# Graph weight ahead of the edge sum, one sum buffer, combine and routing in pieces of five tiles

**Trace summary.** The page is one execution under the profiler, slowest core; times in us unless marked ns, Lnnn a source line. Parts: engine busy times, 40 slices in busy tenths (PEclk is TensorE's granted clock), DMA queues, the critical chain, the costliest instruction groups (busy, mean ns, idle before and its releaser), DMA issues.

```text
span 1469.6 us, 24883 instructions
## 1 busy us (share of the span) xinstructions
PE 1122.0 (76%) x5733; PEld 893.6 (61%) x5734; DVE 898.1 (61%) x2426; ACT 406.5 (28%) x1394; POOL 782.6 (53%) x758
## 2 busy tenths in 40 slices
PE   0496768367676777777777768971799999999994
PEld 0495545234343434556556537771699999999994
DVE  7765788656777676666766747888444444444441
ACT  0003556121111112223222205523233333333331
POOL 5002555477777777777777766800244444444431
PEclk9999788666878777987888968955799999999997
DMA  6000010133333333333333332379222222222223
GB/s 164 0 1 1 1 58 0 32 87 100 99 99 98 100 100 101 100 99 99 99 99 100 100 94 75 98 233 314 59 36 36 36 36 37 39 36 38 38 36 102
DMA packets 78776, 113.27 MB, mean 77 GB/s; under 512 B 27373, under 2 KB 60369, under 8 KB 78546
## 3 DMA queue, kind: packets, MB, share of 16 engines
q0 software_dynamic: 31872, 72.62, 20.1%
q1 hardware_dynamic: 46866, 40.22, 8.9%
HBM read 95.26 MB, written 20.74 MB: 79 GB/s over the span
## 4 chain that ended last, share of the span: by engine, by line
PE 50%; DVE 19%; POOL 10%; issue 9%; DMA 7%; DVEq 2%; ACT 2%; POOLq 1%; ACTq 0%; SPq 0%
PE ps L1074 14%; PE ps L1083 13%; POOL arena_w L1339 4%; PE ps L856 4%; PE ps L951 4%; DVE arena_b L381 3%; POOL arena_b L1339 3%; PE ps L977 3%; DVE arena_b L382 3%; PE ps L863 3%; DMA arena_w<-y_table,idx_g 3%; PE ps L883 2%; DMA arena_b<-y_table,idx_g 2%; PE ps L987 2%; DVE arena_b L541 2%
## 5 line engine op out<-in xcount | busy, mean ns | idle before, releaser
L1339 POOL DMA_INDIRECT arena_w<-y_table,idx_g x224 | 227.8, 1017 | 84.1 <-issue 38.4
L1339 POOL DMA_INDIRECT arena_b<-y_table,idx_g x216 | 219.2, 1015 | 65.8 <-issue 35.0
L1387 POOL DMA_INDIRECT x_rows<-arena_w,token_of x56 | 108.8, 1944 | 228.8 <-DVE arena_w L819 217.4
L541 DVE TENSOR_TENSOR arena_b<-arena_b,ps 128x256 f32 (+1 forms) x440 | 154.7, 418 | 106.1 <-PE ps L951 90.1
L1074 PEld LDWEIGHTS ps<-arena_w,arena_b 128*128 128x128 f32 x1792 | 210.8, 193 | 2.8
L1074 PE MATMUL ps<-arena_w,arena_b 128*128 128x128 f32 x1792 | 211.0, 276 | 0.0
L951 PE MATMUL ps<-arena_w 128*128 128x256 f32 x448 | 161.3, 481 | 58.6 <-DMA arena_w<-y_table,idx_g 37.0
L1083 PE MATMUL ps<-arena_b,arena_w 128*128 x896 | 202.5, 379 | 0.0
L1246 ACT ACTIVATE arena_w<-ps,arena_b 128x128 f32<-128x128 f32 x448 | 128.0, 369 | 268.7 <-PE ps L1074 268.7
L951 PE MATMUL ps<-arena_b 128*128 128x256 f32 x432 | 156.0, 487 | 51.9 <-DMA arena_b<-y_table,idx_g 28.4
L1167 ACT ACTIVATE idx_g<-arena_a 128x1 int32 x440 | 85.8, 203 | 364.2 <-DMA arena_w<-y_table,idx_g 170.7
(11 more groups left out here) (218 smaller groups left out, 1578.3 us busy)
## 6 DMA issues: line engine op xcount, KB each, us to landing
arena_b<-in_L_ffn_W SPq DMA_DIRECT2D x1, 8192.0 KB, 27.4
arena_a<-in_L_ffn_W SPq DMA_DIRECT2D x1, 8192.0 KB, 23.2
arena_w<-y_table,idx_g POOLq DMA_INDIRECT x224, 2.8
x_rows<-arena_w SPq DMA_DIRECT2D x27, 128.0 KB, 1.7
arena_b<-y_table,idx_g POOLq DMA_INDIRECT x216, 2.8
x_rows<-arena_b SPq DMA_DIRECT2D x1, 3200.0 KB, 21.3
out_x<-x_rows SPq DMA_DIRECT2D x1, 3125.0 KB, 11.8
arena_b<-in_x SPq DMA_DIRECT2D x1, 3072.0 KB
```

The source lines that it names most:

```text
L541: V.tensor_tensor(block_h, block_h, step_sum(u), ALU.add).then_inc(added, 1)
L1339: G.indirect_dma_start(out=rows_of[half][u], out_offset=None, in_=y_table, in_offset=bass.IndirectOffsetOnAxis(ap=idx_g[:, at:at + 1], axi ...
L1387: G.indirect_dma_start(out=x2_rows, out_offset=bass.IndirectOffsetOnAxis(ap=token_of[:, t:t + 1], axis=0), in_=yt[b], in_offset=None, boun ...
```

**Timings so far.**

- median of three runs: 1471.72 us
- profiled execution: span 1469.6 us
- busy, PE / DVE / ACT / POOL: 1122.0 / 898.1 / 406.5 / 782.6 us
- span until the first gather is on its way: 0 to 303 us
- edge steps: 303 to 885 us
- combine, routing, tokens: 885 to 1043 us
- experts and end: 1043 to 1470 us

**Reference program.**

```python
xn = _layernorm(x)
x  = x + gnn(xn) + mix(xn)
x  = x + ffn(_layernorm(x))

# gnn: row = src, col = dst of each edge
deg = segment_sum(ones, row, N)
dinv = where(deg > 0, rsqrt(max(deg, 1)), 0)
h = segment_sum((dinv[row] * dinv[col])[:, None] * x[col], row, N)
h = h @ W + b
return where(h >= 0, h, 0.2 * h)

# mix: linear attention t (8 heads, elu + 1), then
x1 = layer_norm(t + x, ln1_g, ln1_b)
y  = gelu(x1 @ W1.T + b1) @ W2.T + b2
return layer_norm(y + x1, ln2_g, ln2_b)

# ffn: top two of eight experts
probs = softmax(x @ Wr + br)
weights = the two largest, divided by their sum
xe = layer_norm(x) * ln_g[e] + ln_b[e]
y_e = gelu(xe @ W1[e] + b1[e]) @ W2[e] + b2[e]
out = weights[0] * y_first + weights[1] * y_second
```

**Modification.** The rows that the first node pass writes to the table are now `dinv * (xn @ W)` instead of `dinv * xn`: two more products per tile on TensorE, and ScalarE copies the result out with the scale. The sum starts at the graph bias instead of zero, in one buffer, and each edge step adds its product scaled by the row's `dinv`. VectorE makes the one-hot rows of group g + 2 between the sums of group g. `x` is loaded a second time into `x_base`, and the normed `mix` is added to it beneath the edge steps. The combine is a leaky step, an add and moments over five tiles at once; scores come from transposed pieces of five tiles with weights whose column means are taken away. The routing works on logits and on bf16 one-hot matrices; the gates are stored earlier, and the loads of the experts' weights are issued by ScalarE.

```diff
 def sum_rows / sum_step            # VectorE
-                    if u > 1 or i_is_late(g):
-                        dve.wait_ge(added, g * R + (u - 1))
-                    block_h = (h_all, h_odd)[u % 2][:, ds(at_block[u] * D, D)]
-                    V.tensor_tensor(block_h, block_h, step_sum(u), ALU.add).then_inc(added, 1)
+                if u or i_is_late(g):
+                    dve.wait_ge(added, g * R + u)
+                block_h = h_all[:, ds(block * D, D)]
+                V.scalar_tensor_tensor(out=block_h, in0=step_sum(u), scalar=deg[:, ds(block, 1)], in1=block_h,
+                                       op0=ALU.mult, op1=ALU.add).then_inc(added, 1)
+            def sums_and_hots(g, half):
+                sum_block = group_at(g, at_sum)[1]
+                hot_tile, hot_block = group_at(g + 2, at_hot)
+                dve.wait_ge(summed, g * R + R)
+                for u in range(R):
+                    sum_step(g, u, sum_block[u])
+                    hot_rows(half, u, hot_tile[u], hot_block[u])
 def ffn_front, ffn_back            # VectorE
                 normed(work[b][1], tile_of(xn_all, t), t).then_inc(a_x1[b], 1)
+                V.tensor_tensor(tile_of(x_base, t), tile_of(x_base, t), ln2b_r, ALU.add).then_inc(b_in, 1)
...
+            def add_mix(c, b, t):
+                w0 = work[b][0]
+                dve.wait_ge(b_in, t + 1)
+                c.link(V.scalar_tensor_tensor(out=w0, in0=tile_of(xn_all, t), scalar=mv_flat[:, ds(t * 2, 1)],
+                                              in1=ln2g_r, op0=ALU.subtract, op1=ALU.mult))
+                c.count(V.scalar_tensor_tensor(out=tile_of(x_base, t), in0=w0, scalar=rstd[:, ds(t, 1)],
+                                               in1=tile_of(x_base, t), op0=ALU.mult, op1=ALU.add))
 the combine                        # VectorE
+            def leaky(c):
+                part = tiles_at(h_all, c)
+                V.scalar_tensor_tensor(out=part, in0=part, scalar=0.2, in1=part,
+                                       op0=ALU.mult, op1=ALU.max).then_inc(c_lk, 1)
+            leaky(0)
+            for c in range(UPS):
+                if c + 1 < UPS:
+                    leaky(c + 1)
+                dve.wait_ge(c_lk, c + 1)
+                part = tiles_at(h_all, c)
+                V.tensor_tensor(part, part, tiles_at(x_base, c), ALU.add).then_inc(c_x2, 1)
+                dve.wait_ge(c_x2, c + 1)
+                for t in range(c * UP, (c + 1) * UP):
+                    V.bn_stats(stats[:, t, :], tile_of(h_all, t)).then_inc(c_st, 1)
...
+            newton(c, rstd2[:, :], 2 * NT)
 the one-hot matrices of the routing # VectorE
-                                part_f[:, :].unsqueeze(2).broadcast_to([P, NT, P]),
-                                slot_iota.unsqueeze(1).broadcast_to([P, NT, P]),
+                                part_b[:, mine].unsqueeze(2).broadcast_to([P, NT, P]),
+                                iota_b[:, :].unsqueeze(1).broadcast_to([P, NT, P]),
                                 ALU.is_equal).then_inc(s_hots, 1)
 def pass1_front                    # TensorE
                 if i:
                     pe.wait_ge(m_exp[b], i * 5)
+                    pe.wait_ge(s_y, t - 1)
...
+                for k in range(KC):
+                    last = T.matmul(bank(4 + b)[:, D:2 * D], nT[b][:, k * P:(k + 1) * P],
+                                    gw_sb[:, k * D:(k + 1) * D], start=(k == 0), stop=(k == KC - 1))
                 last.then_inc(m_qkv[b], 1)
 combine and scores                 # TensorE
-            pe.wait_ge(added, STEPS)
-            staggered(pe, combine_front, combine_back)
-            pe.wait_ge(s_small, 7 * 16)
-            staggered(pe, route_front, route_back)
+            turn_tiles(0)
+            pe.wait_ge(c_wr, KC)
+            for c in range(UPS):
+                if c + 1 < UPS:
+                    turn_tiles(c + 1)
+                score_tiles(c)
 def place, pass1_back              # ScalarE
-                A.activation(y_all[:, ds(t * D, D)], xt, ACT.Identity, bias=y_shift[:, ds(t, 1)],
-                             scale=y_scale[:, ds(t, 1)]).then_inc(s_y, 1)
...
+                A.activation(y_all[:, ds(t * D, D)], bank(4 + b)[:, D:2 * D], ACT.Copy,
+                             scale=dinv[:, ds(t, 1)]).then_inc(s_y, 1)
```

More of the change, by code:

```diff
@@ L79, in gps_layer @@
     SLOTS = XT * P
+    UP = 5
+    UPS = NT // UP
+    assert NT % UP == 0 and UP * P <= 1024
     with ExitStack() as ctx:
@@ L159, in gps_layer @@
         ln2g_r, ln2b_r, b2_r, gb_r = reps
+        xT = [carve(arena_w, b * UP * D, UP * D) for b in range(2)]
+        scoresT = carve(arena_w, 2 * UP * D, UP * P)
         rows_g = [carve(arena_w, at + u * D, D) for u in range(R)]; at += R * D
@@ L512, in _, with group_at @@
                     V.tensor_copy(kvbd[r, c, P + h:P + h + 1], bank(6 + c)[r, P:P + 1]).then_inc(s_bd, 1)
-            tiles = [dve.alloc_register(f"dve_tile{u}") for u in range(R)]
-            def group_at(g):
+            at_sum = [dve.alloc_register(f"dve_sum{u}") for u in range(R)]
+            at_hot = [dve.alloc_register(f"dve_hot{u}") for u in range(R)]
+            def group_at(g, tiles):
                 dve.reg_load(tiles, path[0:1, ds(g * R, R)])
@@ L549, in keep, with means @@
                 return V.tensor_scalar(out_, in_, 1.0, None, ALU.mult)
-            def means(c):
+            def means(c, t0=0, t1=NT):
                 dve.wait_ge(s_tile, c.base)
-                for t in range(NT):
+                for t in range(t0, t1):
                     last = V.bn_aggr(mv[:, t, :], stats[:, t, :])
                 c.link(last)
-                inv_sqrt(c, rstd, mv[:, :, 1], EPS)
+                inv_sqrt(c, rstd[:, t0:t1], mv[:, t0:t1, 1], EPS, t1 - t0)
             def normed(out_, in_, t):
@@ L609, in _ @@
             dve.wait_ge(s_reps, 4 * 16)
[L610 removed]
+            dve.wait_ge(s_xb, 32)
+            EARLY = NT // 2
             def ffn_front(i, b, t, tail):
@@ new lines, in ffn_back, with ffn_turn @@
+            def ffn_back(i, b, t, late):
+                sums_and_hots(t + (FF - 1), b)
+                dve.wait_ge(a_y[b], i + 1)
+                if late:
+                    c = Chain(dve, s_tile, base_late + (t - EARLY) * 4)
+                    mixed(c, b, t)
+                    add_mix(c, b, t - EARLY)
+                else:
+                    mixed(Chain(dve, s_tile, base_x1 + t * 2), b, t)
+            def ffn_turn(i, late):
+                ffn_front(i, 1, i * 2 + 1, False)
+                ffn_back(i, 0, i * 2, late)
+                ffn_front(i + 1, 0, i * 2 + 2, False)
+                ffn_back(i, 1, i * 2 + 1, late)
@@ new lines, in _ @@
+            base_x1 = base[0]
+            ffn_front(0, 0, 0, False)
+            ffn_turn(0, False)
+            with dve.Fori(1, EARLY // 2) as i:
+                ffn_turn(i, False)
+            base[0] += EARLY * 2
+            c = Chain(dve, s_tile, base[0])
+            means(c, 0, EARLY)
+            base[0] += c.n
+            base_late = base[0]
+            with dve.Fori(EARLY // 2, HALF) as i:
+                ffn_turn(i, True)
+            base[0] += (2 * HALF - EARLY) * 4
+            sums_and_hots(NT - 1 + (FF - 1), 0)
@@ L632, in _ @@
+            dve.wait_ge(a_y[0], HALF + 1)
+            c = Chain(dve, s_tile, base[0])
+            mixed(c, 0, NT - 1)
+            base[0] += c.n
+            done = EARLY
             for g in range(FF + NT, GROUPS):
-                sum_rows(g - 1)
                 if g + 1 < GROUPS:
-                    make_hots(g + 1, (g + 1) % 2)
+                    sums_and_hots(g - 1, (g + 1) % 2)
+                else:
+                    sum_rows(g - 1)
+                c = Chain(dve, s_tile, base[0])
@@ L680, in _ @@
-            node_tiles(dve, route_in)
-            base[0] += NT
+                    means(c, EARLY, NT)
+                upto_tile = NT if g == GROUPS - 1 else done + 4
+                for t in range(done, upto_tile):
+                    add_mix(c, t % 2, t)
+                done = upto_tile
+                base[0] += c.n
+            dve.wait_ge(s_tile, base[0])
+            sum_rows(GROUPS - 1)
+            dve.wait_ge(s_small, 7 * 16)
+            dve.wait_ge(c_sum, 1)
+            dve.wait_ge(s_wrz, 1)
@@ new lines, in _, with tiles_at @@
+            for k in range(KC):
+                diag = wr_c[:, k, :].rearrange("p (c x) -> p c x", c=UPS)[:, :, 0:E]
+                V.scalar_tensor_tensor(out=diag, in0=bank(7)[:, 0:E].unsqueeze(1).broadcast_to([P, UPS, E]),
+                                       scalar=-1.0 / D, in1=wr_sb[:, k, :].unsqueeze(1).broadcast_to([P, UPS, E]),
+                                       op0=ALU.mult, op1=ALU.add).then_inc(c_wr, 1)
+            def tiles_at(a, c):
+                return a[:, c * UP * D:(c + 1) * UP * D]
@@ new lines, in leaky @@
+            def leaky(c):
[12 more added lines that the diff above has]
```

(170 more changed lines are left out.)

304 lines of the change are left out of this document (95 added, 209 removed).

**Estimate beforehand.** Prediction: GpSimd's gathers bound the edge steps; nothing overlaps in the 158 us between last edge sum and experts. 1471.7 - 86 + 15 (11 node pass, 4 edge stage) = 1401 us, range 1375 to 1425.

**Outcome.** New time over old: 0.9542, so faster.

The changed kernel takes 1403.21 us (median of four runs, 1402.03 to 1404.21) where the kernel before takes 1470.95 us beside it: ratio 0.9542, 95% interval 0.9528 to 0.9556, 67.7 us less. The profiled executions differ by as much: spans of 1400.1 and 1469.6 us.

| Stretch | before, us | after, us | difference | predicted |
|---|---|---|---|---|
| start to the first edge count on TensorE | 55.6 | 51.1 | -4.5 | 0 |
| to the first gather | 241.7 | 240.6 | -1.1 | +11 |
| first to last gather | 579.7 | 581.2 | +1.5 | +4, with the next |
| last gather to last edge sum | 7.9 | 19.8 | +11.9 | |
| to the end of the combine's moments | 72.8 | 26.2 | -46.6 | -86, with the next two |

The account below looks back on a forecast made before the run.

Parts of the forecast that it names:

- 86 us forecast: Last edge sum to first expert matmul: replacing the tile passes makes about 72 us in place of 158, 86 saved.
- the last one, 15 us for ranks, tokens, first gather and transposes: Behind the one-hot products, before the first expert matmul: these add 15 us to the stretch of about 72 us.
- 11 us forecast: Node pass beneath the sort: two more 256-column graph-weight products per tile lengthen the chain of waits by 11 us.
- The price of a tile: Node pass: two more 256-column products cost 0.85 us a tile, from four 512-column ones taking 3.41 us.
- the adding up: Node pass: 0.85 us more on each of thirteen tiles on the chain of waits makes plus 11 us.
- 4 us forecast for VectorE coming close to the gathers' pace: Edge stage: VectorE's bias add, two wide steps per tile and waiting sums near the gathers' 10.5 us a group; 4 us allowed.
- the strongest way to a slower kernel: Edge stage: serial sums at 0.42 us with one-hot rows, 12.5 us a group, cost 110 us, ending near 1507; slower 0.03.

**Why the prediction was right, and which of its steps were wrong.**

The forecast was 1401 us in a range of 1375 to 1425; 1403.2 us were measured. The total is right, but three of its terms are not, and their errors cancel; that it came within 3 us is luck in part.

**The main cause, and it was in the forecast.** After the last edge sum the kernel before spent 158.2 us until the experts' first matmul, and the changed one spends 82.4 us. In the combine, from the last sum to its moments, 72.8 us became 26.2: before, each tile went through three GpSimd steps behind the edge steps, about 2.6 us a tile in the chain of waits. With those three steps put back there, behind VectorE's norm of each tile, the kernel took 1435.9 us, 32.7 us more, although the last sum then ended 11.5 us earlier; from the last sum to the last add 72.2 us passed instead of 24.4. That the steps are done on five tiles at once is not the cause: with the leaky step and the add tile by tile the kernel took 1403.3 us, the same time, and the routing ended only 2.9 us later. The other half, 76.4 us to 35.1 from the moments to the products that invert the slot list, is mostly the second tile pass that followed the combine: its norm no longer stands ahead of the scores, and its transposes and scores run beneath the moments. From the moments to the first step on the scores 35.8 us became 5.5. Top-two and ranks, on logits now, went from 21.1 us to 12.7, and the one-hot and inverting products from 19.5 to 16.9. This half rests on the two traces alone, and no run undid it.

**The size of that gain: 86 us forecast, 75.9 us measured.** The step that was mis-sized is the last one, 15 us for ranks, tokens, first gather and transposes. From the inverting products to the first expert matmul alone 21.0 us pass, and the token list waits 14.2 us for the gates and rows to reach memory (954.8 to 969.0 us). The forecast counted engines and left the transfers out. In the 61.3 us behind the last sum the changed kernel moves 345 GB/s, in the 158 us of before 177 GB/s. The Trainium skill's page "DMA: Bandwidth & Descriptors" (Specifications) gives about 358 GB/s as a core's limit to memory; by that rule the stage would stand close to a bound. But from 895 to 930 us this kernel moved 399 GB/s, above that figure, so the measurement decides, and the mean of 345 does not show a bound. What shows that the transfers made the wait is a run: with the second weight matrix loaded behind the tables the first expert gather started at once, at 954.9 us instead of 969.0. TensorE then waited for the weights until 973.3 us, and the kernel took 1399.9 us in one run. With the bias loads in another queue the gather started at 964.3 us and the kernel took 1398.9 us. Both orders mostly move the wait.

**The node pass: 11 us forecast, nothing lost.** The step said that the two more products, 0.85 us a tile, would add up over thirteen tiles on the chain. From the first edge count to the first gather the changed kernel needs 240.6 us, before 241.7. With the products left out the kernel took 1401.2 us, so they cost about 2 us, hardly clear of the noise. The price of a tile came out, 0.86 to 0.94 us on the chain of the changed kernel, but by luck: the 3.41 us that it was read from are two products of 512 columns, which leave two instructions each, and not four, so that row makes 1.7 us of two new ones. The same two take 1.72 us in 17 of 25 tiles before, and the new ones ran at that faster rate. The step that failed is the adding up. Without the products TensorE sits idle for 35.7 us in front of its turns, waiting for VectorE's exchanges, and with them for 22.1: much of the new work falls into waits that were there anyway. And with more work between the turns the granted clock from 118 to 270 us is 0.93 instead of 0.86: the 512-column products of a tile, 1.72 us otherwise, took over 2.5 us in eight of 25 tiles before, in seven without the new products and in four with them. One of these four, 3.41 us from 144.6 us, ran at a granted clock of 0.50, the lower of its two levels (1.2 GHz); those from 150.5 us, 1.72 us, at 1.00 (2.4 GHz).

**The edge stage: 4 us forecast for VectorE coming close to the gathers' pace; 13.4 us measured, in another place.** The pace did not suffer: 440 gathers took 581.2 us, before 579.7. So the strongest way to a slower kernel, 12.5 us a group with the serial sums, did not come about. The loss is behind the last gather, 19.8 us instead of 7.9: the two steps that add the normed `mix` (`add_mix`) to thirteen late tiles, 0.92 us a tile, sit on VectorE between the last sums. With them and the bias add taken out from beneath the edge steps the last sum ended 11.5 us earlier, 7.5 us behind the last gather. The forecast took a load on VectorE as a rate over the stage, and did not ask what is left to do when the last rows arrive.

**Not in the forecast: 4.5 us at the start.** The sum buffer is now filled by ScalarE instead of cleared by GpSimd. Before, a negation of the sort on VectorE took 5.29 us while GpSimd cleared 6,400 columns, and ended when that did. With the clearing put back the kernel took 1407.6 us, 4.4 us more. The Trainium skill's page "SBUF — State Buffer" (Who interferes with whom) says that VectorE's two-port forms, which `tensor_scalar` can take, and GpSimd share a pair of ports, and that the later one stands still until the first is done; by that rule the negation ends with the clearing, and the trace agrees: a step of 0.29 us took 4.51 and ended 0.15 us behind the clearing.

So the forecast's sum of -86, +11 and +4 us was -71; measured were -75.9, -1.1 and +13.4, with -4.5 at the start and -1.3 behind, in all -69.4 us between the profiled executions.

**What to carry to other kernels.**

Work that can be done beneath a stage bound by something else should leave the stretch where nothing overlaps; here that was worth far more than wider instructions. When such a stretch is halved, add up its transfers as well as its engines, since the same bytes now have half the time. And when work is put beneath a long stage, look at its end: what was put off until the last inputs arrive comes back on the path. A price per tile adds up only where the engine has no waits left that the new work can fill.

**What the runs showed of the hardware.**

- TensorE's granted clock was 0.93 of full speed between 118 and 270 us with two more products per tile and 0.86 without them, and their 14.5 us of busy time cost about 2 us of the whole.
- bf16 operands did not make the one-hot product of 3,200 columns faster, with one operand repeated along the innermost axis: 3.485 us, before 3.493.
- GpSimd's 256-column steps of 0.73 us took 1.86 to 2.06 us in the run with the mix put back, now and again while VectorE was working beside them; why was not tried.
- In the changed kernel 32 KB of biases in four-byte runs took 31.5 us to land beside the 8 MB weight load, and 9.5 us with that load put off.
